# A four-layer graph network on eight cores: split first load, an unscaled first normalisation, half-sized GpSimd operations, another buffer for one product, and a new issue order

## The edit

1. Graph 0's rows are loaded in two halves of 128 rows, each with its own semaphore, and now are the first loads; `W_qk` and `W_v` follow, then graph 0's adjacency. (Before: `W_qk`, graph 0's rows, its adjacency, `W_v`.) 
2. Layer 0 subtracts the mean and clips at zero, but doesn't divide by the deviation. Since the products are linear, the reciprocal deviation is multiplied into `qk0` and into the softmax weight `w_prob` instead.
3. GpSimd's 128x512 operations become two of 128x256.
4. `xw0` goes to `v_rows` (free after the graph's second context step) instead of `rows`. `hid` frees its two banks one by one.
5. New slots, owners and banks for all steps; one idle transpose less in all (27, 26).

```diff
 DUE = {
-    "load_wqk": (0,), "load_x": (50, 530, 690, 1273), "load_adj": (210, 769, 1115, 2431),
-    "stats0": (353, ...), "load_w": (370, 927, 848, ...), ... "v0_mm": (850, 1491, 1806, 2613),
-    ... "x1": (1642, 2474, 2651, 4364), ... "xw0_mm": (8626, 10091, 11969, 12258),
-    ... "store": (11548, 11925, 11730, 11970, 12774, 12702, 12819, 12892),
+    "load_x": (0, 4, 5, 10), "load_wqk": (1,), "load_w": (2, 9, 8, 12, 14, 16, 18, 19, 20),
+    "load_adj": (3, 6, 11, 13), ... "v0_mm": (735, 1250, 1505, 2091),
+    ... "x1": (1714, 2312, 2611, 3723), ... "xw0_mm": (8977, 9939, 11250, 12122),
+    ... "store": (10957, 11163, 11753, 11787, 12508, 12576, 12723, 12689),
 OWNER = {
-    "norm0": "VVGV", "adj_t": "SSSS", "split_hi": "VSSSSVSSS", "adj_hi": "SSSS", "split_lo": "VGGGVGGGV",
-    "adj_lo": "GGGG", "qk0": "SVSS", "norm1": "VVGG", "q1": "SVSS", "k1": "SVVV", "v1": "SVVS", "x1_bias": "VVGG",
-    "pt": "SSSSSSVSVVSSVSSSVVVSVSVVSSSSSSVS", "s_wide": "GGGV", "r": "VSSV", "c_hi": "SSSS", "c_lo": "VGGG",
-    "x2_bias": "GGGG", "norm2": "GVVG", "norm3": "GVGG", "alpha": "VGVV", "alpha_hi": "SVSS", "xw1": "VVSS",
-    "alpha_lo": "VGGV", "y1_hi": "SVSV", "xw0": "SSSS", "y1_lo": "GGGV", "xw0_bias": "VVVG",
+    "split_hi": "VSVSSVSSS", "split_lo": "VGGGVVGGG", "adj_t": "SVVS", "adj_hi": "SVSS", "adj_lo": "GGGG",
+    "norm0": "VVGV", "qk0": "SVVS", "x1_bias": "GGGG", "norm1": "GVSS", "q1": "SSSS", "k1": "SVVS", "v1": "SSVV",
+    "pt": "VVVSSVVSVVVSVVSSVSSVVSVVSSSSVVSS", "s_wide": "GVVG", "r": "VSSS", "c_hi": "SVVV", "c_lo": "VGGV",
+    "x2_bias": "GGVV", "norm2": "GGVS", "norm3": "VGSS", "alpha": "VVVV", "alpha_hi": "SVSV", "alpha_lo": "GVVV",
+    "xw1": "SSSS", "y1_hi": "SSSV", "y1_lo": "GVVG", "xw0": "VSSS", "xw0_bias": "VVGV",
-IDLE = (20, 2, 5)
+IDLE = (20, 3, 3)
...
-    at = part if freed == "pt" else 1 if freed == "hid" else 0
-    return [(first + n, freed, g, at) for n in range(2 if step in WIDE else 1)]
+    return [(first + n, freed, g, part if freed == "pt" else n if freed == "hid" else 0)
+            for n in range(2 if step in WIDE else 1)]
...
-                if step == "load_x":
+                if step == "load_x" and g == 0:
+                    sp.dma_start(x_even[:, 0, 0], x[0, 0:P, :]).then_inc(s_x[0], 16)
+                    sp.dma_start(x_even[:, 0, 1], x[0, P:N, :]).then_inc(s_x_rest, 16)
+                elif step == "load_x":
...
+            def by_half(dst, a, b, op, done_at):
+                for r in range(NT):
+                    last = nc.gpsimd.tensor_tensor(dst[:, r, :], a[:, r, :], b[:, r, :], op)
+                last.then_inc(done_at, 1)
...
                 if step == "adj_lo":
                     pool.wait_ge(*done("adj_hi", g))
-                    nc.gpsimd.tensor_tensor(adj_hl[:, g, 1], adj_t[:, g], adj_hl[:, g, 0].bitcast(F32), ALU.subtract)\
-                        .then_inc(signal(step, g), 1)
+                    by_half(adj_hl[:, g, 1], adj_t[:, g], adj_hl[:, g, 0].bitcast(F32), ALU.subtract, signal(step, g))
...
+                    if step == "norm0" and n == 0:
+                        dve.wait_ge(*done("moments0", g))
+                        for r in range(NT):
+                            last = nc.vector.tensor_scalar(x_norm(g)[:, r, :], x_in(0, g)[:, r, :], moments[:, g, 0, r, 0:1],
+                                                           0.0, ALU.subtract, ALU.max)
+                        last.then_inc(signal(step, g), 1)
...
                 if step == "qk0":
                     dve.wait_ge(*done("v0_ml", g))
-                    nc.vector.tensor_copy(qk0[:, g, :, 0:2 * Q0], halves("v0_mm", g, D + 2 * Q0)[:, :, D:])\
+                    dve.wait_ge(*done("rstd0", g))
+                    nc.vector.tensor_tensor(qk0[:, g, :, 0:2 * Q0], halves("v0_mm", g, D + 2 * Q0)[:, :, D:],
+                                            rstd[:, g, 0].unsqueeze(2).broadcast_to([P, NT, 2 * Q0]), ALU.mult)\
                         .then_inc(signal(step, g), 1)
...
-                    nc.vector.tensor_scalar(w_prob[:, g], w_e[:, g], w_sum[:, g, 1:2], None, ALU.mult)\
-                        .then_inc(signal(step, g), 1)
+                    dve.wait_ge(*done("rstd0", g))
+                    nc.vector.scalar_tensor_tensor(out=w_prob[:, g], in0=w_e[:, g], scalar=w_sum[:, g, 1:2], in1=rstd[:, g, 0],
+                                                   op0=ALU.mult, op1=ALU.mult).then_inc(signal(step, g), 1)
...
                 if step == "xw0":
                     dve.wait_ge(*done("xw0_ml", g))
-                    dve.wait_ge(*done("y1", g))
-                    nc.vector.tensor_copy(rows[:, g], halves("xw0_mm", g, D)).then_inc(signal(step, g), 1)
+                    dve.wait_ge(*done("context", g, 1))
+                    nc.vector.tensor_copy(v_rows[:, g], halves("xw0_mm", g, D)).then_inc(signal(step, g), 1)
```

More of the change, by code:

```diff
@@ L28 @@
 DUE = {
-    "load_wqk": (0,), "load_x": (50, 530, 690, 1273), "load_adj": (210, 769, 1115, 2431),
[3 rows of a table removed]
-    "split_hi": (673, 1252, 1151, 1358, 1687, 2440, 2914, 3251, 2813), "adj_hi": (693, 1304, 1634, 3014),
[3 rows of a table removed]
-    "near_mm": (1142, 2025, 2107, 3203), "bias_turn": (1251,), "w_own": (1278, 2171, 2212, 3354),
-    "bias_cols": (1313,), "w_all": (1343, 2232, 2296, 3795), "w_max": (1384, 2273, 2374, 3867), "load_edge": (1431,),
-    "w_exp": (1458, 2319, 2432, 3912), "w_prob": (1537, 2408, 2552, 3991), "x1": (1642, 2474, 2651, 4364),
[7 rows of a table removed]
@@ L47 @@
[L47 to L52, removed]
@@ L53 @@
-    "x1_bias": (3601, 3533, 3729, 4460),
-    "heads_turn": (3572, 3753, 3662, 3865, 4447, 4692, 4309, 4650, 5216, 5131, 5174, 5540, 5679, 5402, 5833, 6075,
[3 rows of a table removed]
-    "context": (4062, 4873, 5876, 6405, 7030, 7724, 8818, 9061), "s_inv": (4569, 6124, 7126, 8561),
-    "s_wide": (4602, 6158, 7160, 8883), "r_turn": (4830, 6320, 7496, 9018), "r": (4935, 6386, 7674, 9081),
-    "c": (5064, 6629, 7859, 9201), "edge_shares": (5254,), "c_hi": (5418, 6777, 7931, 9274), "edge_weights": (5562,),
[3 rows of a table removed]
-    "h_hi": (6927, 7821, 8993, 10149), "h_lo": (7066, 7919, 9141, 10248), "u2_mm": (7267, 7940, 9165, 10305),
@@ L65 @@
-    "u2_ml": (7363, 8036, 9282, 10400), "u_hi": (7431, 8104, 9397, 10469), "u_lo": (7495, 8269, 9461, 10533),
[6 rows of a table removed]
-    "edge_mm": (9260, 10187, 11326, 11707), "e_relu": (9326, 10229, 11394, 11749),
[8 rows of a table removed]
-    "x_out": (11500, 11877, 11683, 11910, 12727, 12654, 12760, 12844),
-    "store": (11548, 11925, 11730, 11970, 12774, 12702, 12819, 12892), "hid_m1": (11753, 11729, 12520, 12664),
+    "load_x": (0, 4, 5, 10), "load_wqk": (1,), "load_w": (2, 9, 8, 12, 14, 16, 18, 19, 20),
+    "load_adj": (3, 6, 11, 13), "load_bqk": (7,), "load_rows": (15,), "load_edge": (17,),
[3 rows of a table added]
@@ new lines @@
+    "adj_turn": (625, 946, 1461, 1892), "xt0_hi": (637, 1180, 1244, 2005), "adj_t": (689, 1063, 1549, 1956),
+    "xt0_lo": (716, 1273, 1333, 2186), "v0_mm": (735, 1250, 1505, 2091), "adj_hi": (752, 1135, 1624, 2054),
+    "adj_lo": (823, 2109, 1854, 2798), "v0_ml": (875, 1391, 1645, 2264), "qk0": (967, 1680, 1893, 2389),
+    "bias_turn": (989,), "near_mm": (1026, 1802, 1979, 2449), "bias_cols": (1123,),
+    "w_own": (1169, 1927, 2149, 2690), "w_all": (1225, 2069, 2232, 3132), "w_max": (1392, 2115, 2278, 3448),
@@ new lines @@
+    "w_exp": (1438, 2160, 2324, 3494), "w_prob": (1610, 2245, 2490, 3573), "x1": (1714, 2312, 2611, 3723),
[8 rows of a table added]
+    "masked": (3193, 3380, 3124, 3505, 3968, 4037, 4105, 4300, 5055, 4926, 4797, 4729, 5123, 5192, 5401, 5530, 6030,
+        6099, 6236, 6167, 6492, 6424, 6561, 6629, 6913, 7357, 7486, 6981, 7763, 7695, 7952, 8055),
+    "neg": (3666, 3491, 3332, 3650, 4060, 4128, 4196, 4392, 5146, 5018, 4889, 4821, 5215, 5283, 5493, 5621, 6128,
+        6252, 6327, 6268, 6584, 6516, 6652, 6721, 7012, 7459, 7583, 7073, 7855, 7786, 8044, 8214),
@@ new lines @@
+    "exp": (3811, 3559, 3355, 3712, 4356, 4159, 4257, 4454, 5188, 5090, 4991, 4844, 5389, 5487, 5586, 5833, 6172,
+        6323, 6422, 6521, 7161, 6668, 6865, 6767, 7063, 7519, 7617, 7309, 7916, 7818, 8162, 8261),
+    "edge_shares": (3482,),
+    "heads_turn": (4032, 3785, 3552, 3941, 4505, 4371, 4414, 4709, 5337, 5428, 5156, 5199, 5613, 5657, 5854, 6010,
[3 rows of a table added]
+    "edge_weights": (3801,), "context": (4265, 4842, 5748, 6396, 7118, 7740, 8308, 8682),
+    "s_inv": (4634, 5968, 7299, 8388), "s_wide": (4666, 6000, 7332, 8421), "r_turn": (4752, 6054, 7406, 8548),
[4 rows of a table added]
@@ L83 @@
+    "h_hi": (6271, 7716, 9330, 9911), "h_lo": (6364, 7832, 9471, 10012), "u2_mm": (6545, 7890, 9420, 10034),
+    "u2_ml": (6727, 7984, 9609, 10128), "u_hi": (6964, 8064, 9676, 10196), "u_lo": (7050, 8190, 9742, 10259),
[10 rows of a table added]
+    "alpha_hi": (9963, 10918, 11476, 11887), "alpha_lo": (10035, 10985, 11543, 11933),
[5 rows of a table added]
```

(66 more changed lines are left out.)

## The computation

```python
# layer 0: gated values
qk = x @ W_qk.T;  q, k = split(qk)                 # 64 columns each
v = x @ W_v.T
w = softmax(sum((q @ k.T) / 8 * adj, -1, keepdims=True), axis=1)   # over the nodes
out = w * v
# layer 1: attention with 8 heads of 32
scores = (q @ k.T) * SCALE * (adj + adj)           # multiplied, not masked
out = (softmax(scores) @ v).reshape(...) @ Wo.T + bo
# layer 2
out = (adj @ (x @ W + b)) / adj.sum(-1)
# layer 3
Xw = x @ Wv + bv;  e = leaky_relu(sj + si + ab)    # sj, si: Xw times two halves of aw
A = adj * exp(e);  T = A / (A.sum(-1) + 1e-12)
out = relu(x@Wk[0] + bk[0] + (T@x)@Wk[1] + bk[1] + (T@T@x)@Wk[2] + bk[2])
# before each layer
layernorm(x) = (x - mean) / sqrt(var + 1e-5)
```

## Baseline

| | before |
|---|---|
| time, median of 3 runs | 144.12 us (143.65 to 144.7) |
| span of the profiled execution, slowest core (core 2) | 143.4 us, 0.7 us under the median time |
| spans of the 8 cores | 139.4 to 143.4 us |
| mean granted clock of the 8 cores | 0.971 to 0.999 of full speed |
| TensorE matmul busy (core 2) | 130.1 us, 91% |
| VectorE busy | 122.8 us, 86% |
| ScalarE busy | 88.3 us, 62% |
| GpSimd busy | 69.4 us, 48% |
| chain that ended last | TensorE 56%, VectorE 29%, DMA 4%, issue 4%, ScalarE 3% |

### One profiled run, no edit

One profiled execution on the slowest core, in us unless ns is written; L12 is line 12 of the kernel. 1 busy time (PEld: TensorE's weight loads), 2 busy tenths in 40 slices (PEclk: granted clock), 3 DMA queues, 4 the chain that ended last, 5 costly groups with the idle time before them and its releaser, 6 DMA issues.

```text
span 143.4 us, 3352 instructions; the slowest of 8 cores (139.4 to 143.4 us)
## 1 busy us (share of the span) xinstructions
PE 130.1 (91%) x1120; PEld 116.7 (81%) x1120; DVE 122.8 (86%) x413; ACT 88.3 (62%) x243; POOL 69.4 (48%) x133
## 2 busy tenths in 40 slices
PE   5839999799993999999999999999999999987980
PEld 5729998698892688698768897998799999987980
DVE  1298399999999698999999999979779768999894
ACT  3130971486991497998899989694461715655410
POOL 2234789176792029310386461774037967621350
PEclk9996899999999599999999999999999999999997
DMA  3999999300000000000000000000000000011104
GB/s 96 245 313 282 195 238 199 86 0 0 7 0 0 0 0 7 2 5 0 0 0 5 2 2 5 0 0 0 5 0 0 5 0 0 2 37 58 57 0 146
DMA packets 7500, 7.16 MB, mean 50 GB/s; under 512 B 694, under 2 KB 7356, under 8 KB 7484
## 3 DMA queue, kind: packets, MB, share of 16 engines
q1 hardware_dynamic: 7484, 6.95, 17.9%
HBM read 5.90 MB, written 1.05 MB: 48 GB/s over the span
## 4 chain that ended last, share of the span: by engine, by line
PE 56%; DVE 29%; DMA 4%; issue 4%; ACT 3%; SPq 1%; POOL 1%; DVEq 0%; ACTq 0%
PE work L861 31%; PE work L847 12%; PE work L950 6%; PE work L965 6%; DMA heads<-in_L_gnn_W_v 4%; DVE spare L834 2%; DVE rows L564 2%; DVE x_even L839 2%; DVE spare L660 2%; DVE x_even L564 2%; DVE spare L598 2%; DVE stats L650 2%; DVE xt_hl L665 2%; DVE x_odd L598 2%; DVE heads L729 1%
## 5 line engine op out<-in xcount | busy, mean ns | idle before, releaser
L499 ACT ACTIVATE heads<-heads,s_neg 128x256 f32<-128x256 f32 x64 | 31.6, 500 | 0.3 <-POOL s_neg L389 0.3
L729 DVE CUSTOM_DVE_ANT_0 heads<-work,adj_n 128x256 f32<-128x256 f32 x64 | 23.3, 414 | 1.6 <-PE work L950 1.6
L847 PE MATMUL work<-ident,heads 128*128 128x128 f32 x128 | 18.4, 275 | 2.1 <-DVE k_cols L713 2.1
L861 PE MATMUL work<-w_h,xt_hl 128*128 128x256 f32 (+1 forms) x144 | 19.8, 283 | 0.4 <-DVE xt_hl L665 0.4
L861 PE MATMUL work<-w_v,xt_hl 128*128 128x384 f32 (+1 forms) x96 | 17.9, 331 | 2.0 <-DVE w_v L626 1.8
L861 PEld LDWEIGHTS work<-w_h,xt_hl 128*128 128x128 f32 x144 | 18.0, 189 | 1.0 <-DVE xt_hl L665 1.0
L847 PEld LDWEIGHTS work<-ident,heads 128*128 128x128 f32 x128 | 14.4, 140 | 4.1 <-DVE k_cols L713 2.3
L861 PEld LDWEIGHTS work<-w_v,xt_hl 128*128 128x128 f32 x96 | 14.8, 195 | 3.1 <-DVE w_v L626 2.1
L389 POOL TENSOR_SCALAR s_neg<-s_top 128x2 f32<-128x2 f32 x32 | 6.1, 195 | 21.7 <-DVE s_top L729 21.6
L861 PE MATMUL work<-left_hl,adj_hl 128*128 128x258 f32 (+1 forms) x96 | 13.8, 288 | 0.8 <-DVE left_hl L803 0.8
L509 ACT ACTIVATE heads<-work 128x512 f32<-128x512 f32 x21 | 11.9, 590 | 2.0 <-PE work L847 1.9
(11 more groups left out here) (142 smaller groups left out, 304.1 us busy)
## 6 DMA issues: line engine op xcount, KB each, us to landing
x_even<-in_x SPq DMA_DIRECT2D x4, 256.0 KB, 6.6
adj_n<-in_adj SPq DMA_DIRECT2D x4, 256.0 KB, 6.7
heads<-in_L_gnn_Wk SPq DMA_DIRECT2D x4, 256.0 KB, 8.0
out_x<-x_even SPq DMA_DIRECT2D x8, 128.0 KB, 1.7
edge_rows<-in_L_gnn_bk SPq DMA_DIRECT2D x3, 128.0 KB, 7.4
heads<-in_L_gnn_W_v SPq DMA_DIRECT2D x1, 256.0 KB, 5.9
heads<-in_L_gnn_Wq SPq DMA_DIRECT2D x1, 256.0 KB, 8.0
heads<-in_L_gnn_Wv SPq DMA_DIRECT2D x1, 256.0 KB, 6.3
```

The source lines that it names most:

```text
L499: last = nc.scalar.activation(row_slot(g, h)[:, at], row_slot(g, h)[:, at], ACT.Exp, bias=s_neg[:, g, h, r:r + 1], accum_out=s_sum[:, g, r ...
L729: last = nc.vector.tensor_tensor_reduce(row_slot(g, h)[:, r * N:(r + 1) * N], scores_ps(g, h)[:, r * N:(r + 1) * N], adj_n[:, g, r, :], SC ...
L847: last = nc.tensor.transpose(dst[:, k * 256 + r * P:k * 256 + (r + 1) * P], src(r, k), ident[:, :])
L861: last = nc.tensor.matmul(dst[:, r], lhs(p, k, r), rhs(q, k, r), start=begins, stop=ends)
```

## Measured

Slower: a run takes 2.9% more time than it did.

The changed kernel took 148.11 us (147.34 to 149.4), the kernel before on the same chip 144.16 us: a ratio of 1.029, 95% interval 1.022 to 1.036. It is slower. The ratio leaves out executions in a second, slower state, in which the cores of one die run at a lower clock.

The account below looks back on a forecast made before the run. TensorE was taken to bound the kernel between 60 and 121 us, so only its idle time or clock could change. Minus 1.0 to 1.4, minus 0.8, minus 0.4, plus 0.8: about minus 1.8, giving 142.3 us (139.8 to 144.9).

Parts of the forecast that it names:

- most of it kept as the queue of TensorE's work moves forward: At the start: most of the minus 1.0 to 1.4 us for the first product was to last.
- The clock: Granted clock, 0.971 on the core that sets the time: called as large a term, but taken as unchanged.
- The start: Before 11 us, TensorE's first product waits for the first weight's split: minus 1.0 to 1.4 us.
- The cast: 128x256 cast in the first weight's split, held by an overlapping GpSimd operation: 1.39 to about 0.4 us, minus 1.0.
- the landing of `W_v`: At the start, `W_v` was to land about 0.4 us sooner, with graph 0's adjacency moved behind it.
- The gain of 0.8 us between 30 and 60 us: Graph 3's layer 0 done earlier may fill a third of TensorE's idle time there: minus 0.8 us.
- The gain of 0.4 us at the end: `xw0` no longer waits for `y1`, and its copy leaves the last chain: minus 0.4 us.
- The loss booked for VectorE's copies and the halves, 0.8 us: VectorE, busy between 30 and 60 us, gets more transposed-head copies, and halved GpSimd operations cost more: plus 0.8 us.
- The sum: All gains and losses over the kernel together: about minus 1.8 us.
- The strongest way to the other side: VectorE's added copies leave TensorE waiting in attention, then some 5 us at half clock: net cost 2.5 us, 145.8 us.

## Review

### Why the prediction was wrong

The prediction was 142.3 us with a range up to 144.9 us; the kernel took 148.1 us, 2.9% slower than before (interval 2.2 to 3.6%).

**The main cause is the place of four weight splits in the engines' streams, ahead of the landing of their loads.** A split makes the rounded high part and the remainder of a weight; the four are those of `n2` (layer 2) and of the three h weights (layer 3). In the changed kernel ScalarE waited up to 4.8 us, and on two cores VectorE about 3 us, for these weights, which nothing needed yet; `qk0`, a step of layer 0 that TensorE needed next, stood behind them, and TensorE waited 1.9 to 3.7 us on six of the eight cores. With those splits at their old slots, and nothing else altered, the kernel took 144.9 us, and the ratio to the kernel before was 1.001 instead of 1.029. With the weights loaded ahead of the last layer's edge inputs and the sum of the edge rows moved behind, and the splits still early, it took 144.3 us (0.998). With the new load order and the early splits put into the kernel before, that rose to 148.4 us (1.025). The rest of the change, taken together, therefore isn't what made it slower. ScalarE worked through its stream in order: on every core `qk0` of the graph began 1.2 to 2.0 us after the start of the first h weight's split and never ahead of it, on core 2 at 32.64 us after 31.46 us. The Trainium skill, "PSUM — Partial Sum Buffer", section "Engine vs sequencer instructions", says that the queues of ScalarE, VectorE and GpSimd are strict FIFO; the trace agrees.

**The step that failed: "most of it kept as the queue of TensorE's work moves forward".** The prediction took the gain at the first product and carried it to the end. An order that is moved forward reaches its waits for loads sooner, too, and a load's landing doesn't move with it. The full tables of the two kernels had all that was needed: the h splits went forward by 3.8 to 7.2 us, and n2's by 6.5 us, while their loads went back behind graph 3's rows, its adjacency and the bias rows. The prediction looked at the loads of graph 0 and `W_v` alone, and no wait for a later load is among its terms. In the kernel before, the three h weights were issued from 17.15 us and first used at 31.7 us, n2 was issued at 8.3 us and used at 29.0 us. In the changed kernel the first h weight was issued at 20.7 us, landed at 31.4 us, and its split stood ready at 26.7 us.

**The clock was taken as unchanged. For the core that sets the time that held; over the eight cores it didn't.** Core 2 was granted 0.971 of full speed on the mean before and 0.975 after: its half-clock stretches moved, from 12 to 16 us and 46 to 50 us to 33 to 40 us. So on this core the clock isn't what made the span 3.1 us longer. After the wait, with TensorE idle from 29.65 to 33.39 us, it ran at half of full speed (1.2 instead of 2.4 GHz) while the factors of the first score products were made: a group of twelve matmuls of 128x256 took 2.9 us where 1.6 us is usual. The mean grant of the eight cores fell from 0.988 to 0.978 in the profiled executions, and was 0.992 with the splits late. Over more executions it was 0.983 before and 0.975 after: as an estimate from these two, 1.2 us of the 4 us by which the time rose. The larger part is the stall itself: with the early splits in the kernel before, the two cores that kept full clock were still 3.75 us longer than such cores without them (143.7 against 139.95 us).

**The start was right in its mechanism and too small in size.** Predicted were 1.0 to 1.4 us for the first product; it came 2.3 us sooner (8.66 us instead of 10.98 us). The cast took 0.29 us instead of 1.39 us, no longer beside a GpSimd operation: 1.1 us where 1.0 us was expected. The term that was too small is the landing of `W_v`: it was used from 6.80 us instead of 8.14 us, 1.3 us sooner where 0.4 us was expected. The Trainium skill, "SBUF — State Buffer", section "SBUF: two separate sides", says that GpSimd and, in some of its operations, VectorE take a shared pair of ports as an exclusive lock for a whole instruction. The trace agrees to 0.14 us: the cast, begun 0.03 us after a GpSimd operation of 1.27 us, ended 0.15 us after it, where by itself it takes 0.29 us.

**The gain of 0.8 us between 30 and 60 us didn't come.** TensorE was idle 3.9 us there on the slowest core instead of 2.5 us. Even with the stall away (the splits late), four cores at full clock were idle 2.4 to 3.2 us.

**The gain of 0.4 us at the end didn't come.** It was to come since `xw0` no longer waits for `y1`. In the last 11.4 us of the slowest core TensorE was idle 4.1 us, against 4.0 us. The wait was hardly there to lose: on core 3 before, `y1` of the last graph ended at 133.01 us and the product that `xw0` copies at 132.97 us. With the splits late, the copy on the same core waited for that product alone, and still began no sooner, at 133.43 us.

**The loss booked for VectorE's copies and the halves, 0.8 us, wasn't where the time went.** The whole new code in the old order took 143.3 us and gained 1.1%, halves included; so the halves don't cost more than the other parts of the code give. A pair of additions on VectorE beside GpSimd took 1.75 us with whole operations and 1.30 us with halves, 0.75 us undisturbed. What remains with the new order, 0.8 to 1.3 us at full clock against the kernel before, may be the added copies or the end; this stays open.

**The sum was taken at its upper end.** Minus 1.0 to 1.4, minus 0.8, minus 0.4 and plus 0.8 give minus 1.4 to 1.8 us, and the prediction used minus 1.8. The 0.4 us changes nothing in the outcome.

**The strongest way to the other side was named wrongly.** It had VectorE in the attention stretch, with a half-clock stretch behind it, for 145.8 us. A TensorE wait followed by half clock is what came, but from loads and in layer 0, and the time was 2.3 us above that.

### What to carry to other kernels

When the steps of in-order engines are moved forward, list each wait on a load that moves with them, and compare its new place with the issue time of the load, not only for the first loads: a wait for data that isn't needed yet can cost as much as one for data that is, if a needed step stands behind it. A preparation that is first used tens of microseconds later belongs behind the critical steps of its engine, or its load ahead of the others; either alone took back the whole loss here. Where half-clock stretches differ between cores, compare full-clock cores with each other, and count the grants by themselves.

### What the runs showed of the hardware

- The loads late in the row take long, and not evenly. The three h weights took 10.8 us from issue to landing (median) on core 2, against 8.3 us before, and the wait for the first of them was 0.5 to 4.8 us on cores that ran the same program. From 17.5 to 28 us core 2 moved 137, 174 and 137 GB/s in stretches of 3.5 us, where the kernel before moved 224, 238 and 100 GB/s and was done by 28 us.
- The issue of a load isn't constant either: on core 2 it took 0.4 to 0.5 us for the first ten loads of 128 KB or more, and up to 2.3 us (line 351) and 2.9 us (an h weight) later in the row, so that the issue of the last load began at 23.3 us, against 19.9 us in the kernel before.
- Half clock came with the stall. Where TensorE waited 1.6 to 3.7 us for `qk0` (seven cores of the changed kernel), a stretch at half clock began between 24 and 33 us; where it waited 0.3 us (core 6), none did, and with the splits late no core had one between 20 and 60 us. In the kernel before with the early splits, cores 1, 5 and 6 were granted 0.953, 0.953 and 0.949 on the mean, against 0.984, 0.988 and 0.986 for the same cores before.
- Half clock came behind another wait as well. In the kernel before TensorE waits 2.1 us for a copy of VectorE on all eight cores, until 44 to 46 us, and on five of them a stretch at half clock lies at 44 to 50 us. With the new code in the old order that wait is 1.4 us and two of the eight have the stretch; with the splits late or the weights ahead it is 1.4 to 1.5 us on the cores that show it, and none has the stretch. That is one execution of each kernel, and no run varied this wait alone.
